# Placing attention b's unrotated score pairs in twos on TensorE

## The edit

The even pair of each two stays where it was; the odd one moves forward to stand directly behind it, on TensorE and ScalarE alike. The distance between two couples is that of two single pairs. With the numbers of the table the four groups had single pairs at steps of 1.62, 1.66, 2 and 2; they now have couples at 3.24, 3.32, 4 and 4. No computation is added or left out.

```diff
--- before.py
+++ after.py
@@ -117,7 +117,7 @@
 
     for j in range(GROUPS):
         for q in range(8):
-            put(AT["D"][j] + AT["DS"][j] * q, "D", 8 * j + q, "B")
+            put(AT["D"][j] + AT["DS"][j] * (q - q % 2) + 0.01 * (q % 2), "D", 8 * j + q, "B")
         for p in range(5):
             put(AT["N"][j] + AT["NS"][j] * p, "N", 5 * j + p, "B")
     for kind in ("BV", "BT", "BO"):
```

## The program it belongs to

```python
num = jnp.exp(jnp.einsum('bhqd,bhkd->bhqk', q_rot, k_rot) * scale)
den = jnp.sum(jnp.exp(jnp.einsum('bhqd,bhkd->bhqk', q, k) * scale), axis=-1, keepdims=True)
attn = num / den
attn = jnp.where(causal[None, None], attn, 0.0)
y = jnp.einsum('bhqk,bhkd->bhqd', attn, v)
```

## The kernel as it stood

| | |
|---|---|
| time, median of 3 runs | 2786.49 us (2779.28 to 2787.03) |
| the profiled execution's own time | 2800.06 us |
| its span | 2798.3 us |
| TensorE matmul busy | 2200.6 us (79%) |
| ScalarE busy | 1458.6 us (52%) |
| VectorE busy | 1356.2 us (48%) |
| unrotated score products (L918) | 1024, mean 417 ns |
| their exponentials (L1156) | 1024, mean 591 ns, ScalarE idle before them 192.5 us |

### One profiled run, no edit

The page is one execution under the profiler, slowest core; times in us unless marked ns, Lnnn a source line. Parts: engine busy times, 40 slices in busy tenths (PEclk is TensorE's granted clock), DMA queues, the critical chain, the costliest instruction groups (busy, mean ns, idle before and its releaser), DMA issues.

```text
span 2798.3 us, 72710 instructions
## 1 busy us (share of the span) xinstructions
PE 2200.6 (79%) x27269; PEld 1480.5 (53%) x27269; DVE 1356.2 (48%) x2972; ACT 1458.6 (52%) x3580; POOL 587.0 (21%) x619
## 2 busy tenths in 40 slices
PE   3676869788797988879787887969788797877785
PEld 2454546555464655546455554646555464545444
DVE  4355345554544545454454645445463544544433
ACT  1224746556464655636455573746556365555562
POOL 0012121221212122121212222221212222122211
PEclk8688879899897989879899998989898898988887
DMA  5225142331514233151432415142231513323221
GB/s 172 85 70 180 48 163 88 110 130 63 185 52 161 91 107 134 52 191 51 138 114 86 151 55 196 51 154 102 98 135 53 198 51 125 119 86 109 74 90 39
DMA packets 147669, 304.78 MB, mean 109 GB/s; under 512 B 13985, under 2 KB 47777, under 8 KB 147249
## 3 DMA queue, kind: packets, MB, share of 16 engines
q1 hardware_dynamic: 147272, 299.52, 31.3%
HBM read 169.64 MB, written 128.59 MB: 107 GB/s over the span
## 4 chain that ended last, share of the span: by engine, by line
PE 42%; DMA 18%; issue 15%; DVE 12%; ACT 7%; SPq 3%; POOL 3%; DVEq 0%; ACTq 0%; POOLq 0%
PE gu_bank L1029 8%; DMA b_scr<-src_b 8%; PE d_bank L1045 5%; PE o_bank L961 4%; ACT s_bank L1156 4%; PE gu_bank L1057 4%; PE s_bank L939 4%; DVE top L1313 4%; DMA pack_b<-b_scr 3%; DMA xn<-o_scr_B 3%; DMA o_scr_B<-o_raw 2%; PE gu_bank L994 2%; PE s_bank L946 2%; PE s_bank L905 2%; PE s_bank L918 2%
## 5 line engine op out<-in xcount | busy, mean ns | idle before, releaser
L1156 ACT ACTIVATE s_bank<-s_bank 128x512 f32<-128x512 f32 x1024 | 604.3, 591 | 192.5 <-PE s_bank L918 190.6
L1146 ACT ACTIVATE probs_B<-s_bank 128x512 f32<-128x512 f32 x640 | 345.5, 597 | 438.5 <-PE s_bank L946 433.7
L1575 POOL TENSOR_TENSOR h<-tmp,h 128x512 fp32r<-128x512 f32 x192 | 245.6, 1279 | 877.9 <-DVE h L1439 877.9
L1421 DVE SCALAR_TENSOR_TENSOR tmp<-tmp,gu_bank 128x512 f32<-128x512 f32 x192 | 131.7, 686 | 389.9 <-ACT tmp L1185 389.9
L918 PE MATMUL s_bank<-pack_b 48*128 48x512 f16 x1024 | 207.3, 417 | 112.9 <-DMA pack_b<-b_scr 44.5
L939 PE MATMUL s_bank<-pack_b 48*128 48x512 f16 (+3 forms) x1024 | 149.3, 353 | 156.5 <-DMA pack_b<-b_scr 138.1
L1029 PE MATMUL gu_bank<-xT,w_g 128*128 128x256 f32 x1536 | 241.3, 297 | 18.3 <-DVE tmp L1421 15.5
L1045 PE MATMUL d_bank<-w_d,h 128*128 128x256 f32 x1536 | 238.5, 299 | 4.7 <-POOL h L1575 4.4
L1029 PE MATMUL gu_bank<-xT,w_u 128*128 128x256 f32 x1536 | 236.5, 293 | 0.4 <-DVE tmp L1427 0.4
L1029 PEld LDWEIGHTS gu_bank<-xT,w_g 128*128 128x128 f32 x1536 | 200.8, 192 | 46.6 <-DVE tmp L1421 21.6
L1045 PEld LDWEIGHTS d_bank<-w_d,h 128*128 128x128 f32 x1536 | 201.9, 195 | 34.9 <-issue 25.6
(11 more groups left out here) (145 smaller groups left out, 3497.5 us busy)
## 6 DMA issues: line engine op xcount, KB each, us to landing
pack_b<-b_scr SPq DMA_DIRECT2D x128, 512.0 KB, 5.7
b_scr<-src_b SPq DMA_DIRECT2D x192, 256.0 KB
pack_a<-a_scr SPq DMA_DIRECT2D x64, 512.0 KB, 4.9
a_scr<-src_a SPq DMA_DIRECT2D x96, 256.0 KB
x<-in_L_attn_a_x_dram SPq DMA_DIRECT2D x32, 512.0 KB, 5.1
o_scr_A<-o_raw SPq DMA_DIRECT2D x64, 256.0 KB, 2.0
o_scr_B<-o_raw SPq DMA_DIRECT2D x64, 256.0 KB, 2.2
rden_on<-r_scr_A SPq DMA_DIRECT2D x32, 256.0 KB
```

The costliest lines, as they stand in the source:

```text
L1146: act.activation(probs["B"][:, n % RING, :], score_bank(s, "N", n // 2, n % 2)[:, :], ACT.Exp, scale=SM_SCALE)\
L1156: act.activation(bank[:, :], bank[:, :], ACT.Exp, scale=SM_SCALE, accum_out=den[:, 0, j, 2 * tile + e, t:t + 1]).then_inc(den_exp, 1)
L1421: dve.scalar_tensor_tensor(t, t, 1.0, gu_bank[0][:, :], ALU.add, ALU.mult).then_inc(gu_taken, 1)
L1575: pool.tensor_tensor(h[1][:, i % 2, :], tmp[:, i % 2, :], h[0][:, i % 2, :].bitcast(F32), ALU.subtract)\
```

## Forecast, written ahead of the run

Three stretches shared with attention a were taken as bound by VectorE, TensorE and ScalarE. Bank waits of 3.6 us a sequence less 1 us saved make 2.6 us, over 16 sequences 42 us: 2828 us, between 2782 and 2862.

## On the chip

The edit cost 3.3% of the run time.

The changed kernel takes 2876.37 us (median of 4 runs, 2862.21 to 2877.32); the kernel before took 2782.89 us in the runs beside it. The ratio is 1.0331, with a 95% interval from 1.0285 to 1.0377: 93 us slower. The profiled execution took 2876.12 us, against the 2800.06 us of the one shown of before, so the two traces differ by 76 us; the one of before lies 17 us above its kernel's median.

The account below looks back on a forecast made before the run.

Parts of the forecast that it names:

- The first group costs nothing: Unrotated pairs that share no stretch with attention a: they run ahead of a wait for a load and should cost nothing.
- The second group, beside the maxima, costs 1.5 us a sequence: Beside attention a's maxima, VectorE busy 19.75 of 22 us: waits for banks, an item behind couples twice, 1.5 us.
- two standstills of about 1 us: Second group: attention a's item stands directly behind the couple, or behind little dense work, twice, about 1 us each.
- The third group costs 1.2 us: Stretch shared with attention a, TensorE busy 22.19 of 23 us: one standstill of about 1 us behind a couple; 1.2 us.
- that kind of wait: A couple's second pair also waits for the item just ahead of the couple, with dense products standing behind it.
- The fourth group costs 0.9 us: Stretch shared with attention a, ScalarE busy 14.95 of 17 us: one standstill of about 1 us behind a couple; 0.9 us.
- A couple saves TensorE time, about 1 us a sequence that counts: TensorE, 0.60 us a couple against 0.39 a single: at most 0.18 us for each of 256 couples, 46 us.

## Afterwards

### Why the prediction failed on the size

The prediction was 2828 us, with a range from 2782 to 2862; measured were 2876 us. The direction and the mechanism held, the size did not: 42 us were forecast, 93 came.

**The main cause.** The score banks are two pairs, used in turn by attention a, attention b's rotated scores and the unrotated pairs. A couple, two unrotated pairs in a row, fills both. So the item behind a couple has to wait until ScalarE has gone through the couple's first pair, and the couple's second pair has to wait until the item ahead of the couple has been read. A sequence has four groups of unrotated pairs: the second stands among the scores of attention a whose maxima VectorE takes, the third and fourth among attention a's second scores and b's rotated ones, the first beside no other user of these banks. A slot, one pass of the loop, takes 6.00 us longer after the change; 2.64 of them lie in the stretch of the second group and 2.97 in that of the third. With couples in the first group alone, the kernel took 2787.09 us beside 2786.11, so they cost nothing there, ahead of a wait for a load; with couples in the second group alone it took 2814.85. And when ScalarE's exponentials of these pairs were cut from 0.59 to 0.27 us, the waits they end shrank by just two exponentials (1.34 to 0.70 us, 0.92 to 0.27), those that others end stayed, and couples cost 38 us in place of 93. The third and the fourth group were not run alone; there the cause rests on the waits in the trace and on the cut exponentials.

The Trainium skill, Perfetto Trace Analysis, section Matmuls, says that independent matmul groups should rotate through different PSUM banks so that reading one out overlaps the products of the next. This trace agrees: behind a single pair the next item started after 0.32 us without a wait, behind a couple it stood for 1.34 us.

Point by point:

- *The first group costs nothing, since TensorE waits for a load behind it.* Right: ratio 1.0002 with couples in that group alone. Whether the wait for the load hides a loss or there is none, this doesn't tell.
- *The second group, beside the maxima, costs 1.5 us a sequence.* It was 2.64. The waits were foreseen, and so was the second pair's wait for the maxima; of the two standstills of about 1 us that were expected behind couples one came, 0.92 us, and the waits for the maxima grew by 1.25. TensorE's idle time in the stretch rose from 1.92 to 3.77 us, by 1.85. Not foreseen was that TensorE, which stood for 0.80, 0.24, 0.92 and 1.57 us within 11 us, would then get the lower of its two clock levels: the slots with that spell take 31.3 to 31.5 us, those without 30.1 to 30.3, against 28.4 before.
- *The third group costs 1.2 us.* This is the step that failed most: it was 2.97. The prediction counted one standstill of about 1 us behind a couple. It was 1.34, and two couples of the group also had their second pair wait, 0.86 us for rotated scores and 0.81 us for the couple before. The prediction named that kind of wait, but with the one standstill counted its 1.2 us left only some 0.2 for it. TensorE's idle time in this stretch rose from 0.92 to 3.82 us, by 2.90, which is nearly the whole loss.
- *The fourth group costs 0.9 us.* The stretch grew by 0.84 us, but the agreement is luck. TensorE did stand for 1.25 and 0.97 us behind couples in one slot, but its other waits for ScalarE and VectorE in the stretch fell by as much: all waits that have a releaser took 3.80 us a slot before and 3.83 after. What grew is gaps without a releaser (2.32 to 2.75 us) and time at the lower clock (5.4 to 6.7 us). In other traces with single pairs in this group the stretch took 37.31 and 38.20 us in place of 40.19, so the 0.84 depends on the execution that was profiled.
- *A couple saves TensorE time, about 1 us a sequence that counts.* Wrong: TensorE's busy time fell by 4.1 us in the whole run, 0.26 us a sequence. The unrotated products themselves got 11.1 us cheaper (207.3 to 196.2 us), but the products with the up weights alone, on which the spells of low clock beside the maxima fall, went from 236.5 to 244.4. The saving had been read off durations, 0.60 us for a couple and 0.39 for a single pair. A single pair is followed by the next instruction after 0.32 us, since the records overlap, so two cost 0.64; a couple is followed after 0.53 or 0.54, and only where it isn't pulled apart by a wait.

In all, 2.6 us a sequence were forecast; measured were 2.64 + 2.97 + 0.84 - 0.45 = 6.00 us a slot, in which the saving is contained.

**What stays open.** What the gaps ahead of attention a's value products come from; they differ by up to 2 us a slot between kernels, so a difference of a few us in a stretch that holds them says nothing. That is also why moving two items of attention a behind a dense product, meant to remove the waits behind two couples, couldn't be judged by its time: it gained 13 us with couples (2863.19 us) and 17 us with single pairs (2768.74 us). In three traces with couples in the fourth group each of 33 slots has a gap of this kind, in five with single pairs there 29 of 55 slots have one; whether couples bring them is not shown.

### What to carry to other kernels

Before grouping work that shares a ring of buffers, count the ring: a group as deep as the ring can turn both its ends into waits, one for the reader of what stood ahead and one for the reader of the group's own first part. Price every such end, not the worst one alone, by the time from issue to release (here 1.95 us from a couple's first product to the start of the next item: 0.4 us of product, 1.3 us of exponentials with the read of their sums, and the handing over), less the work that the engine has to do in between. And read a saving in issue time from the distance of starts, not from durations that overlap.
